# Doubled convolution buffers, gates moved behind the convolution, and half of the scan's operand preparation moved into the scan's first rounds

### What is the reference?

```python
xr, gate = jnp.split(x @ W_in.T, 2, axis=-1)                 # 512 channels each
xr = xr + t_emb[:, None, :]
xc = depthwise_conv(xr, W_conv, taps=4, causal) + b_conv
xc = jax.nn.silu(xc)
xn = (xc - mean) / jnp.sqrt(var + 1e-05) * ln_g + ln_b       # over the 512 channels
Bm, Cm, dt = jnp.split(xn @ W_xproj.T, 3, axis=-1)           # 16 each
dt = jnp.tanh(dt @ W_dt.T + b_dt) * 0.01
Ad = 1.0 + dt * -jnp.tanh(A_log)
Bd = Bm * jnp.minimum(jnp.linalg.norm(xn, axis=-1, keepdims=True), 1.0)
def step(h, (ad, bd, xt, ct)):                               # 256 steps
    h = jnp.clip(h * ad[:, :, None] + bd[:, :, None] * xt[:, None, :], -10.0, 10.0)
    return h, jnp.einsum('bd,bdh->bh', ct, h)
y = ys + D * xn
return x + (y * jax.nn.silu(gate)) @ W_out.T
```

### Which lines change?

The convolution's input and sum buffers are doubled, and only the convolution input is projected sample by sample; the gate projections come later, partly in the last rounds of the convolution and partly in the middle stage. The moments are aggregated between the convolutions. In the middle stage the tiles are ordered by half: the first halves of all samples (steps 0 to 127) come first. DVE normalises 12 tiles ahead of the scan, and the other four are normalised by ACT and POOL inside it. The first subtraction of each split moves from DVE to POOL. Only the eight first-half tiles are split ahead of the scan; the other eight are split in scan rounds 0 to 4, B and d of the second half in round 4. The stores of B are issued by two engines, and the operand rows lie in other partitions (0 to 47, 64 to 87 instead of 0 to 50), with padded strides in DRAM. The first load is a whole round of 16 steps instead of 8. The output buffers ytk and ob are single instead of double.

```diff
+XRING = 5
+KU = 88
+X_ROWS = ((0, 3), (64, 2), (80, 1))
+B_GROUPS = ((0, 0), (27, 3))
 RS = 16
 R = S // RS
 RG = RS // 4
+BP = (S + RS) * P
+BD = 51 * BP
 ZR = 8
 CW = 32 * (RS + 1)
...
+FINISHED = [(b, 0) for b in range(B)] + [(b, 1) for b in range(B)]
+IN_FRONT = B + B // 2
+GATES_IN = {5: (0,), 6: (1,), 7: (2, 3)}
+LATER = {0: (8, 9), 1: (10, 11), 2: (12, 13), 3: (14,), 4: (15,)}
+FINISH_LATER = {0: (12,), 1: (13,), 2: (14,), 3: (15,)}
+SECOND_B = 4
...
         mask4 = sb("mask4", [P, 4, 40])
-        xst = sb("xst", [P, 2, RS, C], BF16)
+        xst0 = sb("xst0", [P, RS, C], BF16)
+        conv_bufs = ExitStack()
+        def sbc(name, shape, dt=F32):
+            return conv_bufs.enter_context(nc.sbuf_tensor(name, shape, dt))
+        xrp = sbc("xrp", [P, 2, CT, TAPS - 1 + S])
+        acc = sbc("acc", [P, 2, CT, S])
+        conv_bufs.close()
+        xst1 = sb("xst1", [P, RS, C], BF16)
+        past_conv = sb("past_conv", [P, 2 * CT * (TAPS - 1)])
+        xst = (xst0, xst1)
         bst = sb("bst", [P, 2, RS, P], BF16)
         gateT = sb("gateT", [P, CT, B * S])
         xc = sb("xc", [P, NT, C])
-
-        bpart = sb("bpart", [P, 3, HALVES, B * NS], BF16)
-        dpart = sb("dpart", [P, 3, HALVES, B * NS], BF16)
+        bpart = sb("bpart", [P, 3, HALVES, P], BF16)
+        dpart = sb("dpart", [P, 3, HALVES, P], BF16)
+        xpart = sb("xpart", [P, XRING, 3, C], BF16)
+        xrem = sb("xrem", [P, 2, C])
...
         s = {n: sem(n) for n in names}
+        def store_b(eng, t, which):
+            for j in which:
+                group, first = B_GROUPS[j // 3]
+                at = (group + (j - first) * B) * BP
+                rows = bd_d[at:at + B * (BP + NS)].rearrange("(b q) -> b q", b=B)[:, 0:S * P]
+                rows = rows.rearrange("b (t c) -> t b c", c=P)[:, :, 0:NS]
...
-                      .then_inc(s[name], 16)
-                    at += run * B
-
-            def load_b(slot, first, count, name):
-
-                for lo, hi in ((0, KX), (KX, KU)):
-                    sp.dma_start(bst[lo:hi, slot, first % RS:first % RS + count, :],
-                                 bd_v[lo:hi, first:first + count, :]).then_inc(s[name], 16)
-
-            def store_b(t):
-
...
-                    sp.dma_start(rows[t * P:(t + 1) * P], bpart[:, bp, t, :].rearrange("p (b d) -> p b d", b=B))\
-                      .then_inc(s[f"bd_out{t}"], 16)
+            def store_xn(j):
+                b, t = FINISHED[j]
+                if j < IN_FRONT:
+                    sp.wait_ge(s["xn_ready"], j + 1)
+                else:
...
+            def load_x(i):
+                for at, run in X_ROWS:
+                    sp.dma_start(xst[i % 2][at:at + run * B, :, :],
+                                 xs_d[0:run, :, i * RS:(i + 1) * RS, :].rearrange("k b t c -> (k b) t c"))\
+                      .then_inc(s[f"ld_x{i % 2}"], 16)
+            def load_b(i):
+                for at, row, count in ((0, 0, 27), (64, 27, 24)):
+                    rows = bd_d[row * BP:(row + count) * BP].rearrange("(r t c) -> r t c", r=count, c=P)
+                    sp.dma_start(bst[at:at + count, i % 2, :, :], rows[:, i * RS:(i + 1) * RS, :])\
+                      .then_inc(s[f"ld_b{i % 2}"], 16)
+            def store_d(t):
+                rows = bd_d[24 * BP:27 * BP].rearrange("(k t c) -> t k c", k=3, c=P)
+                sp.dma_start(rows[t * P:(t + 1) * P], dpart[:, :, t, :]).then_inc(s[f"bd_out{t}"], 16)
...
-                sp.wait_ge(s[f"xs_out{k}"], 16 * NT // XS)
-            load_x(0, 0, RS // 2, "ld_xf")
-            sp.wait_ge(s["bd_out0"], 16 * (len(PAIRS) + 3))
-            load_b(0, 0, RS // 2, "ld_bf")
-            load_x(0, RS // 2, RS // 2, "ld_x0")
-            load_b(0, RS // 2, RS // 2, "ld_b0")
-            load_x(1, RS, RS, "ld_x1")
-            load_b(1, RS, RS, "ld_b1")
-            sp.wait_ge(s["yb_done"], 1)
+            sp.wait_ge(s["xcT_ready"], B)
+            sp.dma_start(xst1[24:64, :, :], xst0[24:64, :, :]).then_inc(s["ones_in"], 16)
+            for j in range(B - 2):
+                store_xn(j)
+                store_parts(j)
+            sp.wait_ge(s["zfill"], 16)
+            sp.wait_ge(s["dsplit"], 1)
+            store_d(0)
+            store_xn(B - 2)
+            store_parts(B - 2)
+            store_xn(B - 1)
+            sp.wait_ge(s["bsplit"], 1)
+            store_b(sp, 0, range(3))
+            store_parts(B - 1)
+            parts_stored(B)
+            load_x(0)
+            sp.wait_ge(s["bd_out0"], 16 * 7)
+            load_b(0)
+            load_x(1)
+            load_b(1)
+            for j in range(B, IN_FRONT):
+                store_xn(j)
             load_xn(0)
             load_xn(1)
             for i in range(R):
+                for j in LATER.get(i - 1, ()):
+                    store_parts(j)
+                for j in FINISH_LATER.get(i - 1, ()):
+                    store_xn(j)
                 if i >= 2:
                     store_out(i - 2)
                 if i >= 1 and i + 1 < R:
                     load_xn(i + 1)
+                if i == SECOND_B + 1:
+                    sp.wait_ge(s["bsplit1"], 1)
+                    store_d(1)
+                    store_b(sp, 1, range(6))
                 if i + 2 < R:
                     if i + 2 == R // 2:
-                        sp.wait_ge(s["bd_out1"], 16 * (len(PAIRS) + 3))
+                        sp.wait_ge(s["bd_out1"], 16 * 7)
+                        parts_stored(NT)
                     sp.wait_ge(s["u_done"], (i + 1) * RS)
-                    load_x(i % 2, (i + 2) * RS, RS, f"ld_x{i % 2}")
-                    load_b(i % 2, (i + 2) * RS, RS, f"ld_b{i % 2}")
-                if i == 1:
-                    store_b(1)
+                    load_x(i + 2)
+                    load_b(i + 2)
             store_out(R - 2)
             store_out(R - 1)
-            for t in range(2):
...
+                b, t = FINISHED[j]
+                pool.wait_ge(s["part0"], j + 1)
+                if j >= 2:
+                    pool.wait_ge(s["parts_ready"], j - 1)
+                nc.gpsimd.tensor_tensor(xrem[:, j % 2, :], xc[:, b * HALVES + t, :], xpart[:, j % XRING, 0, :],
+                                        ALU.subtract).then_inc(s["rem_ready"], 1)
+            def leave_second(j):
+                pool.wait_ge(s["part1"], j + 1)
+                nc.gpsimd.tensor_tensor(xpart[:, j % XRING, 2, :], xrem[:, j % 2, :], xpart[:, j % XRING, 1, :],
+                                        ALU.subtract).then_inc(s["parts_ready"], 1)
             def fill_c(i):
...
                     .then_inc(s["cst_ready"], 1)
-            fill_c(0)
-            fill_c(1)
+            leave_first(0)
+            for j in range(1, B):
+                leave_first(j)
+                leave_second(j - 1)
+                if j == B // 2:
+                    pool.wait_ge(s["c_ready"], 1)
+                    fill_c(0)
+                    fill_c(1)
+            leave_second(B - 1)
+            def finish_later(j):
+                b, t = FINISHED[j]
+                row = xc[:, b * HALVES + t, :]
+                pool.wait_ge(s["xn_norm"], j + 1 - IN_FRONT)
+                own.mark(nc.gpsimd.tensor_tensor(row, row, lnr[:, 0, :], ALU.mult))
+                own.settle()
+                nc.gpsimd.tensor_tensor(row, row, lnr[:, 1, :], ALU.add).then_inc(s["xn_late"], 1)
+            def split_second():
+                pool.wait_ge(s["nrm1_ready"], 1)
+                pool.wait_ge(s["ipct_ready"], 1)
+                own.mark(nc.gpsimd.tensor_scalar(nrm[:, 1, :], nrm[:, 1, :], 1.0, None, ALU.min))
+                own.settle()
+                own.mark(nc.gpsimd.tensor_tensor(bnt1[:, :, :], raw_by_half[:, 1, :, 0:NS],
+                                                 nrm[:, 1, :].unsqueeze(2).broadcast_to([P, B, NS]), ALU.mult))
+                own.settle()
+                own.mark(nc.gpsimd.tensor_tensor(rem1[:, :], ipct1[:, 0, :], bnt1[:, :, :].rearrange("p b d -> p (b d)"),
+                                                 ALU.mult))
+                own.settle()
+                for parts, left in ((bpart, rem1[:, :]), (dpart, ipct1[:, 1, :])):
+                    for k in range(2):
+                        own.mark(nc.gpsimd.tensor_copy(parts[:, k, 1, :], left))
+                        own.settle()
+                        own.mark(nc.gpsimd.tensor_tensor(left, left, parts[:, k, 1, :], ALU.subtract))
+                        own.settle()
+                    ins = nc.gpsimd.tensor_copy(parts[:, 2, 1, :], left)
+                    if parts is bpart:
+                        own.mark(ins)
...
+            for i in range(R):
+                tiles = LATER.get(i, ())
+                if i >= 1:
+                    add_xn(i - 1)
+                    if i + 1 < R:
+                        pool.wait_ge(s["y_done"], i * RG)
+                        fill_c(i + 1)
+                for j in tiles:
+                    leave_first(j)
```

(229 more changed lines are left out.)

319 lines of the change are left out of this document (117 added, 202 removed).

### What does the profiler show before the change?

The page is one execution under the profiler, slowest core; times in us unless marked ns, Lnnn a source line. Parts: engine busy times, 40 slices in busy tenths (PEclk is TensorE's granted clock), DMA queues, the critical chain, the costliest instruction groups (busy, mean ns, idle before and its releaser), DMA issues.

```text
span 671.0 us, 8832 instructions
## 1 busy us (share of the span) xinstructions
PE 495.6 (74%) x3238; PEld 291.5 (43%) x3256; DVE 490.5 (73%) x807; ACT 238.7 (36%) x488; POOL 163.2 (24%) x176
## 2 busy tenths in 40 slices
PE   2578988788888877999995210047787999999995
PEld 2454656464655643578885110001232333333333
DVE  2825868677686857547656789638796999999994
ACT  2332554535555350466675264500111111111111
POOL 5320022020201200084000034501242334334331
PEclk9875999999999997999998555558897999999999
DMA  9766061715436070004000045785674765766720
GB/s 362 232 118 118 1 118 25 143 39 104 83 61 124 20 142 0 2 1 188 1 1 0 16 157 217 250 112 98 93 111 82 112 107 116 113 105 118 112 54 23
DMA packets 42213, 65.13 MB, mean 97 GB/s; under 512 B 18327, under 2 KB 33047, under 8 KB 39178
## 3 DMA queue, kind: packets, MB, share of 16 engines
q1 hardware_dynamic: 41130, 61.36, 43.7%
q0 software_dynamic: 784, 3.15, 1.1%
q10 hardware_dynamic: 256, 0.07, 0.0%
HBM read 41.88 MB, written 22.61 MB: 96 GB/s over the span
## 4 chain that ended last, share of the span: by engine, by line
DVE 33%; PE 32%; DMA 17%; ACT 8%; issue 6%; POOL 2%; SPq 1%; DVEq 0%; ACTq 0%
DVE zring L1333 12%; DMA kst<-qk_d 8%; PE bank L694 6%; DVE acc L1195 6%; DMA xst<-xs_d 4%; PE bank L1001 4%; PE bank L962 4%; PE bank L973 4%; PE bank L713 4%; DVE mx L1135 3%; DMA qst<-mT 3%; ACT acc L562 2%; PE bank L750 2%; PE bank L723 2%; ACT xrp L557 2%
## 5 line engine op out<-in xcount | busy, mean ns | idle before, releaser
L1333 DVE CUSTOM_DVE_ANT_0 zring<-zring,bank,hi 128x512 f32<-128x512 f32 x192 | 143.6, 748 | 9.8 <-PE bank L962 3.1
L962 PE MATMUL bank<-xst,bst 128*128 128x512 bf16 x238 | 78.5, 401 | 74.1 <-DMA bst<-bd_d 46.9
L1135 DVE TENSOR_REDUCE mx<-bank 128x2 f32<-128x512 f32 x128 | 79.7, 684 | 12.4 <-PE bank L713 11.5
L962 PEld LDWEIGHTS bank<-xst,bst 128*128 128x128 bf16 x256 | 24.7, 99 | 123.4 <-issue 61.8
L522 ACT ACTIVATE ex<-bank 128x512 f32<-128x512 f32 x128 | 65.6, 645 | 26.1 <-PE bank L723 26.0
L973 PE MATMUL bank<-zring,cst 128*32 128x512 f32 x448 | 71.1, 629 | 1.1 <-DVE zlast L1333 1.1
L381 POOL TENSOR_TENSOR qk<-qk,part 128x512 f32<-128x512 f32 x16 | 19.6, 1230 | 186.7 <-ACT part L484 186.7
L1195 DVE SCALAR_TENSOR_TENSOR acc<-xrp,wcv,acc 128x256 f32<-128x256 f32 x96 | 40.1, 480 | 29.5 <-ACT acc L562 28.9
L1153 DVE TENSOR_TENSOR esum<-ex 128x1024 f32<-128x1024 f32 x32 | 39.1, 1222 | 28.8 <-ACT ex L522 28.3
L856 PE MATMUL bank<-xres,win 128*128 128x256 f32 x256 | 57.6, 382 | 1.4 <-ACT gateT L567 0.7
L694 PE MATMUL bank<-xnT,w 128*128 128x256 f32 x192 | 49.5, 407 | 4.8 <-ACT xnT L469 4.8
(11 more groups left out here) (168 smaller groups left out, 768.2 us busy)
## 6 DMA issues: line engine op xcount, KB each, us to landing
qk_d<-part SPq DMA_DIRECT2D x64, 96.0 KB, 2.5
xs_d<-xpart SPq DMA_DIRECT2D x16, 384.0 KB, 2.6
xst<-xs_d SPq DMA_DIRECT2D x15, 384.0 KB
xn_d<-xc SPq DMA_DIRECT2D x16, 256.0 KB, 2.8
xtk<-xn_d SPq DMA_DIRECT2D x64, 64.0 KB
xst<-xs_d SPq DMA_DIRECT2D x15, 256.0 KB
qst<-qk_d SPq DMA_DIRECT2D x8, 384.0 KB, 4.4
kst<-qk_d SPq DMA_DIRECT2D x8, 384.0 KB, 7.7
```

The costliest lines, as they stand in the source:

```text
L962: mm(bank[t % 4][:, :], bst[:, slot, t % RS, :], xst[:, slot, t % RS, :], start=True, stop=True)\
L1135: v.tensor_reduce(mx[:, :, HEADS[n]:HEADS[n] + 1], bank[4 + n % 4][:, :].rearrange("p (t k) -> p t k", t=HALVES), AX.X, ALU.max)\
L1333: v._custom_dve(bass.dve_ops.TENSOR_ADD_SAT, out=zst[t % ZR], in0=zst[(t - 1) % ZR], in1=bank[t % 4][:, :], s0=hi[:, t:t + 1], s1=0.0).the ...
```

### How fast was the old version?

| | |
|---|---|
| median of 3 runs | 678.54 us (677.97 to 679.74) |
| the profiled execution's own time | 672.83 us |
| its span | 671.0 us |
| PE busy | 495.6 us (74%) |
| DVE busy | 490.5 us (73%) |
| ACT busy | 238.7 us (36%) |
| POOL busy | 163.2 us (24%) |
| PE, second layer's input projection (L856), 256 matmul records | 57.6 us busy |
| POOL, second part from remainder (L410), 16 tiles | 1311 ns each |
| start of the middle stage (moments of all tiles, L1222) | 374.09 us |
| first saturating addition in the chain of waits | 446.19 us |
| loads of x parts in the chain of waits during the scan | 15.83 us and 13.34 us |
| bst load ahead of the scan in the chain of waits | 4.28 us |

### Did it help?

The kernel now needs 6.7% less time.

The kernel after took 632.4 us (median of 4 runs, 628.91 to 635.88) against 678.25 us for the kernel before (median of 4 runs). The ratio is 0.9327, with a 95% interval of 0.9269 to 0.9386. The profiled execution after has a span of 630.3 us, 40.7 us under the 671.0 us before; the one profiled before was 5.4 us under its kernel's median. What follows divides the 40.7 us.

What follows compares the result with a forecast made beforehand. A serial chain was taken to bound the kernel before the scan, and VectorE's additions inside it, except where x loads come late. Sum: 678.5 - 19 - 28 + 6 = 637.5 us; predicted 637 us, range 621 to 655.

Steps and rivals of the forecast that it cites:

- the three terms: Convolution with late gates minus 19 us, middle stage minus 28 us, scan plus 6 us, taken from 678.5 us.
- Convolution: Doubled buffers and gates moved off TensorE: a sample falls from 9.77 to 7.2 us, in all minus 19 us.
- VectorE's 3.33 us of idle time: Convolution: per sample VectorE idles this long for ScalarE's taps; with doubled buffers ScalarE runs ahead.
- Middle stage: Stage between convolution and scan: falls from 72 us to 44 us, minus 28 us.
- the wait at the end is shorter by a few us: End of middle stage: DMA has fewer stores, so the wait shrinks a few us, though the first load doubles.
- three savings in the preparation: Middle stage: fewer subtractions on VectorE 12 us, fewer normalisations 12 us, halved splits and earlier moments 4 us.
- the doubled size: End of middle stage: the first load is twice as long; no time in us was given for it.
- normalising operations: Middle stage: VectorE loses about seven of 16 normalisations, each two operations of up to 0.91 us, saving 12 us.
- VectorE's subtractions: Middle stage: VectorE loses 16 subtractions of 0.73 us to GpSimd, saving 12 us.
- Scan: Rounds 0 to 4 take on added stores, rows and GpSimd work; 6 us more of stalls expected.
- may shorten them: Scan: spread operand rows may shorten the loads that already came late; no size given.
- The rival: Scan: GpSimd and the queue fall behind in five rounds, about 11 us each, 55 us, ending at 687 us; slower 0.04.

### Why the prediction came out right, and where its steps missed

The kernel after took 632.4 us against 678.25 us. The main cause is the shorter path ahead of the scan: the convolution gave 24.5 us and the middle stage 14.0 us of the 40.7 us by which the profiled spans differ. The prediction was that path, shorter by 19 + 28 us, and a scan longer by 6 us. The predicted 637 us lay 4.6 us from the measured 632.4 us, but the three terms missed by 5.5, 14.0 and 11.4 us and cancelled. That the number came so close is luck.

**Convolution: right in kind, mis-sized (-19 us forecast, -24.5 us measured).** The prediction put a sample at 7.2 us from 9.77 us, limited by VectorE. It takes 6.12 us. The chain of waits lies on TensorE, with 0.87 + 1.72 + 3.52 us. VectorE has no idle time either, and its taps come 6.23 us apart. So both were put too high, at 6.6 us for TensorE and 7.0 us for VectorE. The prediction took both the doubled buffers and the late gates into its reckoning, but read VectorE's 3.33 us of idle time as the limit before. There were two limits of nearly one length. TensorE's own work for a sample was 0.87 + 1.72 + 2 x 3.52 = 9.63 us (an estimate from the pieces in the chain of waits after; in the trace before TensorE's matmuls follow each other with only one wait, of 0.39 us), and the chain through ScalarE and VectorE 9.77 us. With the doubled buffers and the gates put back in, a steady sample took 9.57 us; with late gates and one buffer at a time it took 10.60 us, of which 1.13 us was a wait for TensorE that the kernels before and after do not have, at a granted clock of 0.84. Neither half pays more than about 0.3 us in a steady sample alone. The doubled buffers with the new order on TensorE, which projects the input three samples ahead, still made the whole convolution 8.7 us shorter with all gates in it, in the one profiled execution, the fastest of four.

**Middle stage: the step that failed is "the wait at the end is shorter by a few us" (-28 us forecast, -14.0 us measured).** The 28 us were three savings in the preparation, 12 + 12 + 4 us. The shorter wait came on top, without a number. The preparation, up to the first store of B parts, gave 22.2 us, so 5.8 us of the miss lie there. The wait behind it did not shrink, it grew from 11.8 to 20.0 us, which is the other 8.2 us. The load ahead of the scan is a whole round instead of half a round, and it took 10.21 us instead of 4.28 us. With that load halved the first addition came 6.1 us earlier. The last store ahead of it, 5.35 instead of 3.03 us, is about as long as the rest. The prediction named the doubled size and gave it no time.

That leaving eight tiles for later is what shortens the preparation is shown: with all 16 tiles split ahead of the scan the first addition came 23.7 us later. The other edits of this stage, the subtractions on GpSimd and the stores of B on two queues, were not taken out alone.

In the preparation, the term that was sized too large is that of the normalising operations, and the cause is contention. VectorE's subtractions went as forecast (11.1 us for 16, forecast 12). The normalising operations took 13.9 + 13.9 = 27.8 us for 32 before. Ahead of the first store of B parts 18 are left, and they took 19.3 us, so 8.5 us went of the 12 us forecast. At the mean length before, 0.87 us, they would have taken 15.6 us. The kernel before had the same contention where GpSimd worked beside VectorE, on its timeline:

```profile
408.40 2.30 DVE L1233 SCALAR_TENSOR_TENSOR xc<-xc,mv,lnr 128x512 f32<-128x512 f32 x2
```

The prediction moved 16 subtractions to GpSimd and charged VectorE nothing more for it. In the middle stage after the change two normalising operations took this long, with GpSimd's in between:

```profile
368.67 1.40 DVE L1405 SCALAR_TENSOR_TENSOR xc<-xc,rs,lnr 128x512 f32<-128x512 f32 x2
...
371.72 1.60 POOL L455 TENSOR_TENSOR xpart<-xrem,xpart 128x512 bf16<-128x512 f32 x1
...
372.23 3.21 DVE L1405 SCALAR_TENSOR_TENSOR xc<-xc,rs,lnr 128x512 f32<-128x512 f32 x2
```

The same two operations take 1.40 us with GpSimd idle, 2.30 us beside its second subtraction before the change, and 3.21 us beside both subtractions now. GpSimd's operation grows from 1.15 to 1.60 us as well. The Trainium skill, page "SBUF — State Buffer", section "SBUF: two separate sides", says that an operation of VectorE with two SBUF inputs and one of GpSimd that reads SBUF take a shared pair of ports in turn, and that the loser blocks for the whole instruction. The trace agrees in that both engines' operations get longer. This accounts for 3.5 of the 5.8 us. VectorE's wait for ScalarE's norms also grew, from 2.22 to 3.07 us. How the rest divides stays open.

**Scan: the sign was wrong (+6 us forecast, -5.4 us measured).** The prediction counted the added work rightly: in one round GpSimd is busy for 11.79 of 12.50 us and DMA moves 187 GB/s. It then expected more late loads. VectorE's waits fell instead, from 13.1 to 7.6 us, and in a round of 12.50 us with all that work VectorE was busy for its steady 11.94 us. Undoing the spread of the operand rows shows why. With the rows packed into partitions 0 to 50 and the matmul still reading 88 rows, the waits rose to 21.6 us and the scan to 221.7 us from 208.0. That is 13.7 us between two profiled scans, of which the packed one was the longest of its kernel's four executions. The ratios, 0.9435 packed and 0.9327 spread, put the new partitions at about 7 us of the whole time, and their intervals just overlap. Both figures lie above the 5.3 us that the added work costs (below). The prediction had only "may shorten them" for this. The load of x for the eighth round took 9.46 and 10.05 us in two packed kernels and 8.47 to 8.92 us in four spread ones. The Trainium skill, page "SBUF — State Buffer", section "Door 1: The DMA port swizzle (why `[64,N]` ≈ `[32,N]`)", says that partitions 0 to 63 are reached through one half of the DMA ports and 64 to 127 through the other; the shorter loads and waits agree with that, and no run here shows the ports. Its section "Can I just issue two DMAs to hit both halves?" reports only 6% for one pair of transfers. Here the eighth round's load takes 6 to 19% longer packed, and for the kernel the measured waits, 21.6 against 7.6 us, decide.

The added work is not free. With no tile left for the rounds, the scan took 202.7 us, so it costs 5.3 us. It shows in the one long stall after, of 5.87 + 1.27 us, where the kernel without tiles left for later has 1.16 + 0.68 us. The stores of the second half of B and d hold the queue of SP from 485.65 to 492.10 us, and the load for the round after next is issued only behind them. The same stores stand in that queue without the late tiles too, for 5.4 us, so they are only a part of the stall. The padded strides in DRAM, a third difference of the loads, stayed in every experiment, and their share is not known.

**What the prediction did not have.** The tail became 1.5 us shorter: the last transposes now stand ahead of the residual product on TensorE, and VectorE waits 1.58 instead of 3.07 us for them. The attention layer ended 4.7 us later, 293.0 against 288.3 us. Six experiment kernels with the same attention code ended it at 289.8 to 295.3 us, so it varies by that much without any change to it. Whether the two small matmuls that were moved forward there cost anything stays open.

**The rival** (in five rounds GpSimd and the queue fall behind, 687 us) did not occur. GpSimd was busy for 11.79 and 10.68 us of two rounds of 12.50 us, and VectorE had no wait in either.

### What carries over to other kernels?

Before an idle engine is read as waiting for the chain that released it, add up the other engines' work for the same period. Here TensorE had 9.63 us of work in a period of 9.77 us, and in a steady sample neither of the two edits paid without the other. When a path is cut by moving work behind it, price the first transfer at the end of that path by itself, and ask what an earlier start collides with: half the first load started the scan 6.1 us earlier, and the scan in that trace was 6.1 us longer. When more work goes to GpSimd beside VectorE, take VectorE's operations at the length that they have beside it, here 1.2 to 1.6 us instead of 0.7. Where loads come late, the partitions in which small operands lie are a setting worth trying, and they can be tested alone.

### What did the runs show of the hardware?

- The granted clock at the start of the scan differed between the matmul of 88 rows and that of 51. With 88 rows it was 0.66 to 0.73 in the first round of six traces and 0.98 or 1.00 in the second. The kernel before, whose matmul reads 128 rows, had 0.71 in the first. With 51 rows, in one trace, it was 0.50 for two rounds and 0.80 in the third, although TensorE was busy for 12.50 of 12.50 us in the second. The mean clock of a whole execution was 0.893 to 0.908 in all four of that kernel and 0.917 to 0.928 in the four with 88 rows and the same packed loads. The ratios to the kernel before were 0.9532 (0.9478 to 0.9585) and 0.9435 (0.9372 to 0.9498), which overlap. What makes the difference stays open.
- The operand rows lie in partitions 0 to 26 and 64 to 87 after the change (those of x in 0 to 23 and 64 to 87), and not up to 47 as was said ahead of the prediction. A load into them took less time than the same bytes into partitions 0 to 50: 8.47 to 8.92 against 9.46 and 10.05 us for the eighth round's x. The waits in the scan were 7.6 against 21.6 us.
- Two normalising operations of VectorE on 128 x 512 fp32 took 1.40 us alone and up to 3.21 us beside two-input operations of GpSimd.
- Ahead of the scan the last part of a load of half a round took 4.11 and 4.28 us, and that of a whole round 9.07 to 10.85 us. Loads of x behind later waits took 8.47 to 16.60 us with spread rows and 9.46 to 15.54 us with packed ones, so only loads of the same round can be compared.
